# Two graph layers on eight cores: three more weight tiles made early, stored and read back

## The chip, the cores and the metric

The kernel runs on the 8 cores of one Trainium2 chip. One launch does all; every core computes 1250 of the 10000 output rows. The metric is the time on the device in microseconds (us), of the slowest core.

## The reference

```python
h = item_feat @ W_item.T + b_item                 # layer 1
x1 = layernorm(x + relu(adj @ h + x @ W_user.T + b_user))
msg = x1 @ W + B                                  # layer 2
sens = exp(-(1/adj - 1)**2 / (2 * 0.5 * 0.5))
weights = where(adj < 1.0, sens, 0.0)
out = layernorm(x1 + weights @ msg)
```

x is 10000 x 128, adj 10000 x 10000 with about 2% of its entries not zero, all in float32. Layer 2 needs x1 of all 10000 nodes, and each core computes layer 1 for all of them rather than exchange it.

## The kernel before, in words

Each core turns the nodes so that its own 1250 come last, and holds the node rows in 79 tiles of up to 128 nodes: tiles 0 to 63 and 64 to 68 (four full ones and one of 46, padded to 48) are the others', 69 to 78 its own. Layer 1 goes over the columns of adj in nine blocks: blocks 0 to 7 of 1024 nodes, block 8 of 558 (the nodes of tiles 64 to 68). In a block the stream units pass all 79 tiles, two per unit (2048 columns), in block 8 three (1674 columns). Between the stream units stand 79 own units: tile t against the core's own 1250 columns. All 427 units are numbered x = 0 to 426; block 8 begins at unit 391, the last own unit is 409. place_units puts the own units at positions (block, pos).

Every unit goes the same way. SyncE (SP) loads the raw part into one of 7 raw buffers as soon as the unit 7 back is multiplied (L522). ScalarE (ACT) rounds it to the high half (L664, one of 3 buffers, so it waits for the unit 3 back). VectorE (DVE) subtracts to get the low half (L827), in place of the raw. TensorE (PE) does three products: high with feat_high (L879), high with feat_low (L883), low with feat_high (L888). A product "low x" below is that of unit x on DVE, "high x" on ACT.

Layer 2 uses the same own parts. A use of a tile's raw part makes its weights: a mask on DVE (w_mask, L822), then on ACT a log (w_log, L657), exp(-log) (w_invert, L653), a square of (1/a - 1), which goes to ACT (w_act_square, L649) where the use's index u is odd and it is no reread, and to DVE (w_dve_square, L811) else, and a last exp (w_exp, L641 or L644). Each takes 1250 columns. With the use at unit x the stages are put at x, x+2, x+3, x+3 or x+4, and x+5; near the end at x, x+1, x+2, x+2, x+3. Then "apply" multiplies the weights with the tile's message (L923, 2 + 2 + 2 matmuls into three banks). The message exists only once layer 1 of the tile's nodes is done: for tiles 0 to 63 a block later, for 64 to 78 only at the end of block 8.

So the 15 last tiles can't be used straight away. Their own units stand in blocks 0 to 7, and there are two ways for their weights:

- STORED: made at their own unit ("early"), stored to a DRAM tensor by GpSimd (POOL, L578) and, when all units are loaded, read into raw buffers by SP (L532). Tiles 74 to 78, at units 10, 31, 51, 159, 258.
- REREAD: the own unit serves layer 1 alone; the raw part is loaded a second time by POOL five units ahead (w_reload, L581) and the weights are made in block 8, at units 410, 412, ... 426, and the last one at 427 (past the last unit). Tiles 69 to 73 and 64 to 68.

Three buffers (weights) take turns for the weights; in block 8 the feature tables of tiles that are done with serve as further ones (over). place_stages gives each use the buffer that has been free longest.

Each engine runs one program in a fixed order: for x = 0, 1, 2, ... it goes through the stages that are put at x, then through unit x itself. On ACT the order in x is: sums (L612), rstd0, own_sums (L629), own_rstd0, w_exp, w_act_square, w_invert, w_log, high. On DVE: add, stats (L749), rstd, message (L779), own_add (L786), own_stats (L708), own_rstd (with x_own, L794), own_message (L803), w_dve_square, w_mask, low. On PE: the unit, features, user (L902, once per block, 20 units in; the trace has one per block), own_user, apply, turn (transposes), product, own_turn, own_product, own_in. Layer 1 of the core's own nodes ends at unit 409: own_sums at 412, own_turn 413, own_stats 416, own_rstd 417, own_message 420. At x = 427 and after come the sums of block 8, its norm and messages, and the applies of tile 73 (427), 74 to 78 (428), 64 to 68 (429), then a last norm (L976, L708, L839) and the output.

Of the kernel before, what the change touches and what calls it, by code (L numbers as in the profile page):

```python
# [12 lines left out]
class Plan:  # L13
# [50 lines left out]

    def place_units(self):
        direct = self.FIRST_LAST
        self.REREAD = list(range(self.FIRST_OWN, self.FIRST_OWN + 5)) + list(range(direct, self.FIRST_OWN))
        self.STORED = list(range(self.FIRST_OWN + 5, self.TILES))
        early, again = list(self.STORED), list(self.REREAD)
        after = {}  # L70

        def own_unit(b, pos, t):
            after.setdefault((b, pos), []).append(t)

        last = self.BLOCKS - 1
        for pos in (10, 28):
            own_unit(0, pos, early.pop(0))
        for pos in (16, 22, 34):
            own_unit(0, pos, again.pop(0))
        for b in range(1, last):  # L80
            own_unit(b, 6 if b == 1 else 13, (early if b in (1, 3, 5) else again).pop(0))
        for b in (2, 4, 6):
            own_unit(b, 28, again.pop(0))
        assert not early and not again
        slots = [(1, pos) for pos in (9, 13, 17, 21, 25, 29, 33, 38)]
        slots += [(b, pos) for b in range(2, last - 1) for pos in (5, 10, 15, 20, 25, 30, 35, 40)]
        slots += [(last - 1, pos) for pos in (5, 10, 15, 19, 23, 27, 31, 35)]
        slots += [(last, pos) for pos in (1, 3, 5, 7, 8, 9, 10, 11)]
        assert len(slots) == direct
        for t, (b, pos) in enumerate(slots):  # L90
            own_unit(b, pos, t)

        self.units = []
        self.block_start, self.block_end, self.unit_at = [], [], {}
        for b in range(self.BLOCKS):
            most = 2 if b < last else 3
            t, pos = 0, 0
            self.block_start.append(len(self.units))
            while t < self.TILES:
                held = 1  # L100
                while held < most and t + held < self.TILES and self.PAD[t + held] == self.PAD[t]:
                    held += 1
                self.units.append((b, list(range(t, t + held))))
                end = len(self.units) - 1
                t, pos = t + held, pos + 1
                self.unit_at[b, pos] = end
                self.units += [(None, [own]) for own in after.pop((b, pos), [])]
            self.block_end.append(end)
        assert not after
        self.UNITS = len(self.units)  # L110
        self.unit_of_own = {tiles[0]: x for x, (b, tiles) in enumerate(self.units) if b is None}
        self.first_own_unit = min(self.unit_of_own.values())
        self.last_own_unit = max(self.unit_of_own.values())

        self.offset, at = [], 0
        for b, tiles in self.units:
            self.offset.append(at)
            at += sum(self.PAD[t] for t in tiles) * (self.OWN if b is None else self.WIDTH[b])
        self.ADJ = at
# [896 lines left out]
```

## Time and profile before

| | us |
|---|---|
| runs shown | 1390.26, 1384.16, 1381.18; median 1384.16 |
| profiled execution, own time | 1378.6 |
| its span, slowest core (4) | 1376.6 |
| spans of the cores 0 to 7 | 1370.4, 1372.7, 1372.8, 1368.2, 1376.6, 1370.6, 1374.1, 1374.2 |
| outside the span | 2.0 |

The span goes from the first to the last instruction of a core. The profile is of one execution; the median is of three others. Busy times count an engine's instructions; a window's first number is its length, and PEclk is the granted TensorE clock, 1.00 being 2.4 GHz.

### The profile page before, as it was taken

What the parts mean: (1) busy time and instruction counts of PE and PEld (TensorE: products, weight loads), DVE (VectorE), ACT (ScalarE), POOL (GpSimd) and SP (SyncE); (2) the same over time, 40 slices, a digit from 0 to 9 for tenths busy, and PEclk for the clock granted to TensorE, in tenths of its full rate; (3) what the DMA queues carried; (4) which work ended last, traced back from release to release, by engine and by line L of the source; (5) the groups of instructions that cost most, each with busy time, mean ns of one, the idle gap of its engine ahead of it and who ended that gap; (6) DMA issues with size and microseconds to landing.
All of it is one profiled execution on the core that took longest, in us unless ns stands there. A gap on an engine that the chain in (4) does not pass through costs nothing.

```text
span 1376.6 us, 14894 instructions; the slowest of 8 cores (1368.2 to 1376.6 us)
## 1 busy us (share of the span) xinstructions
PE 1328.8 (97%) x5920; PEld 1045.6 (76%) x5920; DVE 1148.6 (83%) x994; ACT 1066.0 (77%) x782; POOL 23.3 (2%) x49
## 2 busy tenths in 40 slices
PE   6899989999999999999999999999999999999996
PEld 5667777777877777777777777778777777788883
DVE  4778889888888899888988898889888988888974
ACT  3656777887878888888878888888788888889852
POOL 1000000000000000000000000000000000000000
PEclk9999999999999999999999999999999999999998
DMA  9999999999999999999989999999989999878840
GB/s 251 329 318 338 321 334 322 326 305 332 330 320 319 325 347 318 345 320 341 335 313 312 344 330 333 328 332 337 329 298 323 339 334 335 297 262 287 295 149 19
DMA packets 68869, 425.87 MB, mean 309 GB/s; under 512 B 7918, under 2 KB 9808, under 8 KB 28864
## 3 DMA queue, kind: packets, MB, share of 16 engines
q1 hardware_dynamic: 63440, 406.07, 87.5%
q0 software_dynamic: 4784, 18.66, 4.4%
q8 instruction: 47, 0.77, 0.2%
q10 hardware_dynamic: 576, 0.20, 0.2%
q14 instruction: 22, 0.18, 0.0%
HBM read 421.05 MB, written 3.84 MB: 309 GB/s over the span
## 4 chain that ended last, share of the span: by engine, by line
PE 84%; DMA 8%; DVE 4%; ACT 2%; issue 1%; SPq 0%; DVEq 0%; ACTq 0%
PE stream L879 20%; PE stream L888 20%; PE stream L883 20%; PE second_own L923 10%; DMA raw<-adj 8%; PE first_own L888 3%; PE first_own L879 3%; PE first_own L883 2%; PE both_own L923 2%; DVE low L827 2%; ACT high L664 1%; PE spare L946 1%; PE stream L902 1%; PE both_own L888 1%; PE both_own L883 1%
## 5 line engine op out<-in xcount | busy, mean ns | idle before, releaser
L827 DVE TENSOR_TENSOR low<-raw,high 128x2048 fp32r<-128x2048 f32 (+2 forms) x427 | 884.2, 2082 | 186.3 <-ACT high L664 185.2
L664 ACT ACTIVATE high<-raw 128x2048 fp32r<-128x2048 f32 (+2 forms) x427 | 742.8, 1744 | 248.7 <-PE stream L888 168.7
L879 PE MATMUL stream<-high,feat_high 128*128 128x512 f32 (+4 forms) x1422 | 390.0, 397 | 19.5 <-ACT high L664 12.3
L888 PE MATMUL stream<-low,feat_high 128*128 128x512 f32 (+4 forms) x1422 | 371.0, 384 | 6.5 <-DVE low L827 6.4
L883 PE MATMUL stream<-high,feat_low 128*128 128x512 f32 (+4 forms) x1422 | 369.2, 382 | 0.0
L879 PEld LDWEIGHTS stream<-high,feat_high 128*128 128x128 f32 (+2 forms) x1422 | 257.0, 190 | 75.3 <-ACT high L664 21.0
L888 PEld LDWEIGHTS stream<-low,feat_high 128*128 128x128 f32 (+2 forms) x1422 | 259.5, 189 | 65.7 <-DVE low L827 16.2
L883 PEld LDWEIGHTS stream<-high,feat_low 128*128 128x128 f32 (+2 forms) x1422 | 261.8, 189 | 52.2
L923 PE MATMUL second_own<-weights,msg 128*128 128x512 f32 x256 | 120.8, 594 | 0.0
L822 DVE SCALAR_TENSOR_TENSOR weights<-raw 128x1250 f32<-128x1250 f32 x66 | 95.9, 1453 | 0.0
L657 ACT ACTIVATE weights<-weights 128x1250 f32<-128x1250 f32 x69 | 85.2, 1235 | 2.3 <-DVE weights L822 2.1
L653 ACT ACTIVATE weights<-weights 128x1250 f32<-128x1250 f32 x69 | 85.1, 1233 | 0.0
L923 PEld LDWEIGHTS second_own<-weights,msg 128*128 128x128 f32 x256 | 45.4, 189 | 34.0 <-issue 30.8
L888 PE MATMUL first_own<-low,feat_high 128*128 128x512 f32 (+2 forms) x158 | 50.5, 401 | 5.5 <-DVE low L827 5.4
L811 DVE SCALAR_TENSOR_TENSOR weights<-weights 128x1250 f32<-128x1250 f32 x36 | 52.3, 1453 | 0.9 <-ACT weights L653 0.9
L879 PE MATMUL first_own<-high,feat_high 128*128 128x512 f32 (+2 forms) x158 | 52.9, 416 | 0.0
L883 PE MATMUL first_own<-high,feat_low 128*128 128x512 f32 (+2 forms) x158 | 50.0, 398 | 0.0
L923 PEld LDWEIGHTS both_own<-weights,msg 128*128 128x128 f32 x128 | 24.3, 190 | 30.6 <-issue 30.6
L644 ACT ACTIVATE weights<-weights 128x1250 f32<-128x1250 f32 x36 | 44.5, 1236 | 0.9 <-DVE weights L811 0.9
L641 ACT ACTIVATE weights<-weights 128x1250 f32<-128x1250 f32 x33 | 40.7, 1234 | 0.0
L649 ACT ACTIVATE weights<-weights 128x1250 f32<-128x1250 f32 x33 | 40.7, 1232 | 0.0
L923 PE MATMUL both_own<-weights,msg 128*128 128x226 f32 x128 | 34.9, 354 | 0.0
(134 smaller groups left out, 626.5 us busy)
## 6 DMA issues: line engine op xcount, KB each, us to landing
raw<-adj SPq DMA_DIRECT2D x312, 1024.0 KB, 9.4
raw<-adj SPq DMA_DIRECT2D x78, 625.0 KB, 8.5
raw<-adj SPq DMA_DIRECT2D x25, 837.0 KB, 6.9
x_blk<-x_t POOLq DMA_DIRECT2D x8, 512.0 KB, 10.6
over<-adj POOLq DMA_DIRECT2D x6, 625.0 KB, 11.1
early_weights<-weights POOLq DMA_DIRECT2D x5, 625.0 KB, 10.7
raw<-early_weights SPq DMA_DIRECT2D x5, 625.0 KB, 3.9
y<-item_t POOLq DMA_DIRECT2D x10, 256.0 KB, 8.9
```

The source lines that it names most:

```text
L641: nc.scalar.activation(w, w, ACT.Exp, scale=-2.0).then_inc(weighted, 1)
L644: nc.scalar.activation(w, w, ACT.Exp, bias=-2.0, scale=-2.0).then_inc(weighted, 1)
L653: nc.scalar.activation(w, w, ACT.Exp, scale=-1.0).then_inc(inverted, 1)
L657: nc.scalar.activation(w, w, ACT.Ln, bias=TINY).then_inc(logged, 1)
L664: nc.scalar.activation(high[x % HALVES][0:rows, 0:cols], raw[x % RAW][0:rows, 0:cols], ACT.Copy).then_inc(high_ready, 1)
L811: nc.vector.scalar_tensor_tensor(w, w, 2.0, w, ALU.subtract, ALU.mult).then_inc(dve_squared, 1)
L822: nc.vector.scalar_tensor_tensor(w, r, 1.0, r, ALU.is_lt, ALU.mult).then_inc(masked, 1)
L827: nc.vector.tensor_tensor(low[x % RAW][0:rows, 0:cols], raw[x % RAW][0:rows, 0:cols], f32(high[x % HALVES][0:rows, 0:cols]), ALU.subtract) ...
L879: nc.tensor.matmul(acc, feat_high[0:TILE[t], t, :], move_high[0:TILE[t], i * wide_all + at:i * wide_all + at + wide], start=starts and i = ...
L883: nc.tensor.matmul(acc, feat_low[0:TILE[t], t, :], move_high[0:TILE[t], i * wide_all + at:i * wide_all + at + wide], start=False, stop=Fal ...
L888: last = nc.tensor.matmul(acc, feat_high[0:TILE[t], t, :], move_low[0:TILE[t], i * wide_all + at:i * wide_all + at + wide], start=False, s ...
L923: last = nc.tensor.matmul(sums_own(2, j), message(t), w[0:TILE[t], at:at + wide], start=i == 0 and j < 2, stop=i == TILES - 1, skip_group_ ...
```

## The change

Two lists and the rule of what is made where are changed. Tiles 66, 67 and 68 are STORED now, with 74 to 78; REREAD are 69 to 73, 64 and 65. In blocks 1 to 6 the own unit at position 6 or 13 is of a STORED tile now, where it was so in blocks 1, 3 and 5 alone. So the early makings are at units 10, 31, 51, 109, 159, 208, 258 and 307, the rereads are used at 410, 412, ... 420 and 427, and which tile's own unit stands at which of the 15 places changes. The DRAM tensor has eight places instead of five.

```diff
         direct = self.FIRST_LAST
-        self.REREAD = list(range(self.FIRST_OWN, self.FIRST_OWN + 5)) + list(range(direct, self.FIRST_OWN))
-        self.STORED = list(range(self.FIRST_OWN + 5, self.TILES))
+        self.REREAD = list(range(self.FIRST_OWN, self.FIRST_OWN + 5)) + list(range(direct, direct + 2))
+        self.STORED = list(range(self.FIRST_OWN + 5, self.TILES)) + list(range(direct + 2, self.FIRST_OWN))
         early, again = list(self.STORED), list(self.REREAD)
...
         for b in range(1, last):
-            own_unit(b, 6 if b == 1 else 13, (early if b in (1, 3, 5) else again).pop(0))
+            own_unit(b, 6 if b == 1 else 13, (early if b < last - 1 else again).pop(0))
         for b in (2, 4, 6):
             own_unit(b, 28, again.pop(0))
```

## Rows read from the trace of the kernel before

**Rows 1.** The page: header and the line of PE in its first part.

```profile
span 1376.6 us, 14894 instructions; the slowest of 8 cores (1368.2 to 1376.6 us)
...
PE 1328.8 (97%) x5920; PEld 1045.6 (76%) x5920; DVE 1148.6 (83%) x994; ACT 1066.0 (77%) x782; POOL 23.3 (2%) x49
```

**Rows 2.** Windows of core 4: length, busy us by engine, clock, DMA share, GB/s.

```profile
393.52:540.34 146.82, 146.82 (x642) 115.89 (x641) 128.96 (x101) 122.64 (x88) 1.06 (x2) 1.00 0.97 325
...
977.22:1124.40 147.18, 147.18 (x641) 115.79 (x641) 126.76 (x99) 119.46 (x85) 1.06 (x2) 1.00 0.95 324
...
1288.00:1317.00 29.00, 26.37 (x167) 24.74 (x166) 28.70 (x59) 21.14 (x20) 2.39 (x5) 0.94 0.75 242
1317.00:1363.40 46.40, 46.40 (x195) 30.79 (x195) 24.23 (x42) 22.82 (x24) 0.00 (x0) 1.00 0.21 68
```

**Rows 3.** Windows of core 4, three stretches of 30 us, same columns.

```profile
780.00:810.00 30.00, 30.00 (x136) 23.86 (x135) 29.71 (x40) 24.02 (x19) 0.00 (x0) 1.00 1.00 352
390.00:420.00 30.00, 30.00 (x128) 23.59 (x127) 25.08 (x13) 22.80 (x16) 0.00 (x0) 1.00 0.93 315
990.00:1020.00 30.00, 30.00 (x131) 23.71 (x130) 24.57 (x13) 24.80 (x17) 0.00 (x0) 1.00 0.88 294
```

**Rows 4.** Waits of core 4 from 977.22 to 1124.40: total us, times, longest.

```profile
ACT high L664 <- DMA raw<-adj: 6.5, 3, 3.5
```

**Rows 5.** Groups by line and shape: count, then busy us, mean ns.

```profile
L822 DVE SCALAR_TENSOR_TENSOR weights<-raw 128x1250 f32<-128x1250 f32 x66 | 95.9, 1453 | 0.0
L657 ACT ACTIVATE weights<-weights 128x1250 f32<-128x1250 f32 x69 | 85.2, 1235 | 2.3 <-DVE weights L822 2.1
```

**Rows 6.** The page: DMA issues, KB of each, us to landing.

```profile
early_weights<-weights POOLq DMA_DIRECT2D x5, 625.0 KB, 10.7
raw<-early_weights SPq DMA_DIRECT2D x5, 625.0 KB, 3.9
```

**Rows 7.** Chain of waits, where block 8 begins: start us, us, what.

```profile
1226.41 1.45 DVE weights L811
...
1229.23 1.38 DVE low L827
```

**Rows 8.** Timeline of PE there, same columns; brackets: idle before, releaser.

```profile
1230.66 0.84 PE L888 MATMUL first_own<-low,feat_high 128*128 128x512 f32 x2 [1.93 <-DVE low L827]
```

**Rows 9.** Windows, two of core 4, then the same two of core 7.

```profile
1124.40:1275.06 150.66, 147.78 (x716) 120.50 (x716) 127.82 (x106) 128.79 (x103) 3.16 (x6) 0.99 0.87 298
1228.00:1238.00 10.00, 8.07 (x45) 7.57 (x44) 9.90 (x12) 8.65 (x7) 0.00 (x0) 0.83 0.58 196
...
1124.15:1273.35 149.20, 146.35 (x716) 119.00 (x716) 127.97 (x106) 129.13 (x103) 3.16 (x6) 1.00 0.91 301
1228.00:1238.00 10.00, 8.09 (x55) 7.57 (x54) 9.90 (x13) 9.88 (x9) 0.40 (x1) 1.00 0.72 237
```

**Rows 10.** Timeline of DVE in block 8: start us, us, line, operation.

```profile
1273.86 1.46 DVE L811 SCALAR_TENSOR_TENSOR weights<-weights 128x1250 f32<-128x1250 f32 x1 [0.68 <-ACT weights L653]
...
1286.62 1.90 DVE L827 TENSOR_TENSOR low<-raw,high 128x1674 fp32r<-128x1674 f32 x1
...
1316.73 1.45 DVE L822 SCALAR_TENSOR_TENSOR weights<-weights 128x1250 f32<-128x1250 f32 x1
```

**Rows 11.** Timeline of ACT in block 8, same columns.

```profile
1269.94 0.45 ACT L629 ACTIVATE y<-both_own,b_user_col 128x226 f32<-128x226 f32 x1
...
1284.99 1.59 ACT L664 ACTIVATE high<-raw 128x1674 fp32r<-128x1674 f32 x1
```

**Rows 12.** Chain of waits, the end of block 8 and the tail.

```profile
1316.86 0.81 PE stream L888 x4
...
1342.05 1.91 PE second_own L923 x4
...
1354.84 1.72 PE second_own L923 x4
...
1361.13 1.91 PE second_own L923 x4
```

## The prediction

> **What bounds the kernel now.** I read the page first. TensorE (PE) is busy 97% of the span of core 4, the slowest [rows 1]. DVE stands at 83% and ACT at 77%, so work put on those two is free only where they keep ahead of PE. The windows, cut at the user product of each block, show where that holds [rows 2]. Of the five windows from 393.52 to 1124.40 us the first and the last stand there; PE is busy for the whole of all five, while DVE idles 12 to 14% and ACT 16 to 19% of them. From 1288 to 1317 the roles turn: DVE is busy 28.70 of 29.00 us and PE waits. From 1317 to 1363.4 PE is busy for all 46.40 us again, with DVE at 24.23 and ACT at 22.82. The third resource is DMA, whose share is 0.95 to 0.99 in the block windows. Only the end of block 7 has waits of ACT for a raw load: 6.5 us in three [rows 4]. The chain of waits names PE from there to the final norm, but for the two places below.
>
> **The change, part by part.** The planner's rules give this. Tiles 66, 67, 68 leave REREAD for STORED. The early makings are at units 10, 31, 51, 109, 159, 208, 258, 307; before they were at 10, 31, 51, 159, 258. No unit is added or moved in position (427 both times), so PE has the same matmuls and weight loads: 0 there.
>
> *Added in blocks 2, 4 and 6 (units 109, 208, 307).* Each making is one mask on DVE at 1453 ns, three ACT passes at 1235 ns [rows 5], and one square on either at the same price (1.45 on DVE [rows 7]). That is 3 x 1.45 = 4.4 us of masks, 9 x 1.24 = 11.1 us of ACT passes and three squares (all three odd in the new count, so ACT: 3.7 us). The nearest test is in the trace: the window 393.52 to 540.34 holds a making (unit 159) and took 146.82 us; 977.22 to 1124.40, with the same number of units and no making, took 147.18 [rows 2]. PE was 100% busy with it and without. The cover is DVE's and ACT's 18 to 30 us of idle time per block, against 1.5 and 4.9 us per making. I take 0. The bounds are 0 and, were each making's ACT passes exposed, 3 x 4.9 = 15 us; the full PE windows put it at the lower end.
>
> *The three stores.* Two of 640 KB and one of 240 KB (48 rows), 1.52 MB written. A store takes 10.7 us to land [rows 6]. It is issued 5 units after its mask, and its buffer is written again 15 units after the mask (109 to 124, 208 to 223, 307 to 322), some 45 us; DVE's wait for it stays free. POOL has only the next x load behind it, 35 units later. The stores start near 385, 680 and 970 us. The stretches there leave room: share 0.93 at 315 GB/s and 0.88 at 294, beside 352 GB/s where the share is 1.00 [rows 3]. I take 0. The most it can cost is 1.52 MB at 352 GB/s, 4.3 us, if all of it delays the loads and all of that reaches PE; nothing is to be gained.
>
> By the Trainium skill ("DMA: Bandwidth & Descriptors", section "Bandwidth") a core gets about 358 GB/s of HBM when both of a pair stream. The stretch at 352 GB/s and share 1.00 agrees with that ceiling. The rule speaks against the change, since every block already runs at 91 to 93% of it; 1.52 MB at that rate would be an estimated 4.2 us if nothing of it were hidden.
>
> *Parity.* Whether ACT or DVE squares a use goes by the parity of its index, and three more early uses ahead flip it for every use from unit 310 on. In block 8, tiles 56, 58, 60, 62 go from ACT to DVE and tiles 57, 59, 61, 63 from DVE to ACT. Here PE is not covered, in three steps:
> (a) Ahead of low 398 DVE now has the square of tile 57, 1.37 us from its start to low's queue [rows 7]; PE stood idle 1.93 us for that low part [rows 8]. The square goes to ACT: -1.37 us. Tile 56's square comes to DVE three units earlier, ahead of low 395, for which PE does not wait. On core 4 the granted clock was 0.83 from 1228 to 1238 after this idle time; on core 7 it was 1.00 after the same one [rows 9]. What the clock cost is the 1.46 us by which the stretch from the user product of block 7 to that of block 8 is longer on core 4 (150.66 us) than on core 7 (149.20) [rows 9]. With only 0.56 us idle I take it that the clock stays.
> (b) Tile 58's square now stands on DVE ahead of low 401, and tile 57's sits on ACT ahead of high 399. Walked with the old durations: PE takes low 398 at 1229.3, is done with 398 at 1230.3, the product at 1231.2, 399 at 1233.8, 400 at 1236.4, and wants low 401 at 1237.5. DVE ends low 400 at 1234.0, the four small rstd steps at 1234.7, the square of tile 58 at 1236.0, the mask of 59 at 1237.4 and low 401 at 1238.8, 1.2 us later than before. So PE waits 1.3 us at 401, and in the same way 0.9 us at 402 and 403. This gives back about 2.2 of the 2.8: 0.65 us of gain stays when unit 409 is multiplied.
> (c) Unit 409 releases own_sums on ACT at 1269.94. From there ACT runs without a break to the end of high 415 [rows 11]. Tile 63's square moves from DVE (1273.86, [rows 10]) into this queue: +1.14 us. Low 415 and with it the whole DVE stretch 1288 to 1317 come -0.65 + 1.14 = +0.5 us later on core 4.
> Bounds of the part: -2.8 us (the stall and the clock won, nothing given back), and +2.6 us (1.14, and the clock lost again for 1.46). I take +0.5.
>
> *Taken from block 8.* Three makings: 3 masks and 3 squares of DVE at 1.45 (8.7 us) and nine ACT passes (11.1 us), their uses at units 422, 424, 426. The rereads at 410 to 420 and the one at 427 stay. The first instruction that goes is the mask of unit 422, at 1316.73 us [rows 10]. It is queued behind the last low part that PE waits for; PE takes over at 1316.86 [rows 12] and is busy until the end [rows 2]. So these 20 us are taken from engines that PE covers: 0. Three rereads (1.52 MB) go and three reads of stored weights come, also 0 in bytes.
>
> *The tail.* The ten applies from 1342.05 on are back to back [rows 12]. Tile 66 and 67 are loaded once units 425 and 426 are multiplied (about 1333 and 1338), 68 once tile 74 is applied (about 1344); with 3.9 us to land [rows 6] all are there by 1349. The first of them is due at 1357. The one left that is made late is now tile 65, mask at unit 427. Its mask starts after the y add near 1339.6, and its last pass ends near 1349. It is due at 1354.84 [rows 12]. 5 us of slack, 0.
>
> **Sum.** 0 + 0 + 0.5 + 0 + 0: span 1376.6 to 1377.1 us, the execution 1378.6 to 1379.1. The median of the runs shown is 1384.16, 5.6 us above the profiled execution, and they spread from 1381.18 to 1390.26. I carry the difference over: 1384.7 us. A measurement of this kernel can tell about 1% (14 us) from no change.
>
> **Rivals.**
> *A, slower: the stores meet a full DMA.* Place: 385, 680 and 970 us, and block 7 after it. For it: shares of 0.95 and more, and three waits for raw loads already [rows 2, 4]. Against: the stretches in question are the emptier ones [rows 3], and the stores at 532 and 824 left their windows full. It decides where a raw part lands later than PE's own backlog; the price is 4.3 us plus one clock loss of 1.46: 1384.2 + 5.8 = 1390.
> *B, faster: step (a) wins and (b) and (c) give nothing back.* For it: the 1.93 us idle and the clock loss are real [rows 8, 9]. Against: ACT's queue after 1269.94 has no gap [rows 11]. 1384.2 - 2.8 = 1381.4.
> *C, faster: the 20 us taken from block 8 count.* For it: DVE is the bound for 29 us just before. Against: all of it lies behind 1316.73 [rows 10]. If one mask and one square stood ahead of that point: -2.9, 1381.3.
> *D: it doesn't do what it says*, because a store or a slot of the planner makes DVE wait, several us each: 1390.
>
> **How the numbers follow.** Forecast 0.62, A 0.13, B 0.12, C 0.08, D 0.05. All of these lie within 1% (1370.3 to 1398.0), and only a mishap larger than those priced leaves it: faster 0.02, same 0.94, slower 0.04. The range takes in the bounds of (a) to (c), -2.8 to +2.6, most of A, and some 2 us on either side for the scatter of a median of such runs: 1379.5 to 1390.0.
>
> **What would show it.** Right: PE still 100% busy in the windows of blocks 3 to 7; the idle before low 398 down to about 0.6 us with the clock at 1.00; new short waits of PE at units 401 to 403; ACT's square (L649) of tile 63 between own_sums and high 415; DVE again nearly full for some 29 us after 1288; ten applies back to back at the end, with no wait for raw. Wrong: PE idle in blocks 2, 4, 6 with a wait for raw behind it (A), a DVE stretch that is shorter than 28 us (C), an earlier start of it (B).

## The result and the profile after

The changed kernel takes 1389.05 us (median of 20 runs, 1383.37 to 1407.01) beside 1383.40 us of the kernel before (20 runs). The ratio is 1.0033, with a 95% interval of 1.0018 to 1.0049: slower by a third of a per cent, 4.6 us of 1383. The forecast was +0.5 us. Two of the 20 runs (1405.3 and 1407.01) fell in a slower state, in which the cores of one die show a lower granted clock; they are left out of the ratio, and without them the median is 1388.0.

The page of the changed kernel, its slowest core (2), with the DMA issues of part 6 (KB of each, median us to landing):

```profile
span 1388.5 us, 14900 instructions; the slowest of 8 cores (1372.5 to 1388.5 us)
...
PE 1331.2 (96%) x5920; PEld 1041.4 (75%) x5920; DVE 1145.7 (83%) x992; ACT 1072.2 (77%) x784; POOL 23.5 (2%) x49
...
raw<-adj SPq DMA_DIRECT2D x312, 1024.0 KB, 13.2
...
early_weights<-weights POOLq DMA_DIRECT2D x7, 625.0 KB, 11.1
raw<-early_weights SPq DMA_DIRECT2D x7, 625.0 KB, 4.4
```

Beside [rows 1] DVE and ACT are nearly unchanged in sum; what stands out is the raw loads. They land in 13.2 us. The same line on the page of before:

```profile
raw<-adj SPq DMA_DIRECT2D x312, 1024.0 KB, 9.4
```

A raw part is loaded when the unit 7 back is multiplied and wanted when the unit 3 back is, so four units lie between; at 146.82 us for 50 units [rows 2] that is 11.7 us, an estimate. A load that lands in 9.4 us is early, one in 13.2 us is late. The windows of core 2, cut at the user products as in [rows 2]:

```profile
core 2: us, PE busy (x) PEld busy (x) DVE busy (x) ACT busy (x) POOL busy (x), PEclk, DMA share, GB/s
396.10:542.83 146.73, 146.73 (x641) 115.88 (x641) 128.19 (x100) 122.81 (x88) 1.07 (x2) 1.00 1.00 328
542.83:689.97 147.14, 146.38 (x632) 114.10 (x632) 127.20 (x99) 122.47 (x88) 1.07 (x2) 1.00 1.00 329
689.97:839.16 149.19, 148.01 (x641) 115.63 (x641) 128.85 (x100) 123.54 (x88) 1.07 (x2) 1.00 1.00 329
839.16:985.47 146.31, 145.89 (x633) 114.40 (x632) 127.90 (x100) 123.95 (x88) 1.05 (x2) 1.00 0.99 326
985.47:1134.63 149.16, 148.08 (x641) 115.63 (x641) 125.53 (x98) 118.41 (x84) 1.12 (x2) 1.00 0.98 324
```

Before, the five windows of core 4 were 146.8, 145.0, 146.8, 145.1 and 147.2. From the second on they are longer, by 2.1, 2.4, 1.3 and 2.0 us, together 7.7 us, and PE is no longer busy for all of them, the sign that the prediction had named for rival A; the DMA share is 0.98 to 1.00. The granted clock is 1.00 throughout. Who ACT waits for changed sides between 540 and 832 us. First the changed kernel (total us, times, longest), then core 4 of the kernel before in the same stretch, where no wait for a raw load stands at all:

```profile
core 2 of [0, 1, 2, 3, 4, 5, 6, 7], span 1388.5 us
...
ACT high L664 <- DMA raw<-adj: 45.2, 45, 2.7
...
ACT high L664 <- PE stream L888: 2.6, 3, 1.7
```

```profile
ACT high L664 <- PE stream L888: 47.3, 44, 2.4
```

By itself this wait proves little: how much it changes from one execution to the next is shown at the end of the stores' experiments.

The first added store is issued on this core at 387.90 us, 8 us ahead of the user product of block 2. The 20 us from there on core 2, first of the changed kernel, then of the kernel before, where they begin at 381.90:

```profile
387.90:407.90 20.00, 20.00 (x87) 15.69 (x86) 17.64 (x10) 16.18 (x11) 0.54 (x1) 1.00 1.00 301
```

```profile
381.90:401.90 20.00, 20.00 (x87) 15.70 (x86) 15.93 (x8) 15.78 (x11) 0.00 (x0) 1.00 0.98 333
```

The 16 engines are nearly full in both, but with the store they move 301 GB/s instead of 333. Core 2 is among the clearer ones: over all eight cores the mean of these 20 us is 309 GB/s (301 to 317) beside 323 (311 to 334) before, and at the second store 315 beside 328. So in the mean of the cores 6.2 MB are moved instead of 6.5 at the first store, with its 0.64 MB among them: the raw loads lose about 0.9 MB of passage for 0.64 MB written.

Not all of core 2's 11.9 us over the slowest core before (4) is the change's. It passed the user product of block 1, ahead of the first added making, at 247.0 us, 2.5 us later than core 4 and 5.9 us later than core 2 in the profile of before, with the same program up to there: executions differ by that much in the part that loads bound. Core 0 of the same execution had 5.5 us of waits for raw loads in the last of the five windows and none in the four ahead of it, and took 1372.5 us.

Block 8 is the second part. Timeline of PE on core 0 of the changed kernel, with the idle time and its releaser in brackets, and the window around the first of the idle times (clock in the third column from the end):

```profile
1225.28 0.72 PE L888 MATMUL first_own<-low,feat_high 128*128 128x512 f32 x2 [0.58 <-DVE low L827]
...
1234.90 0.73 PE L888 MATMUL first_own<-low,feat_high 128*128 128x512 f32 x2 [1.56 <-DVE low L827]
...
1237.75 1.10 PE L888 MATMUL stream<-low,feat_high 128*128 128x384 f32 x6 [0.32 <-DVE low L827]
```

```profile
1223.00:1233.00 10.00, 9.42 (x62) 8.77 (x62) 8.77 (x10) 9.72 (x10) 0.54 (x1) 1.00 0.86 258
```

The 1.93 us of [rows 8] are 0.58 now and the clock stays at 1.00, where core 0 had 0.83 in this window before. New are 1.56 and 0.32 us at units 401 and 402. Then ACT on the same core, from own_sums (L629) past the square of tile 63 (L649), new in this queue, to high 415:

```profile
1265.68 0.45 ACT L629 ACTIVATE y<-both_own,b_user_col 128x226 f32<-128x226 f32 x1
...
1272.08 1.24 ACT L649 ACTIVATE weights<-weights 128x1250 f32<-128x1250 f32 x1
...
1281.88 1.59 ACT L664 ACTIVATE high<-raw 128x1674 fp32r<-128x1674 f32 x1
```

From own_sums to the start of high 415 it is 16.20 us, and 15.05 before [rows 11]. The tail is as it was: from the apply of tile 74 to that of 68 19.09 us, and 19.08 before [rows 12].

```profile
1338.77 1.91 PE second_own L923 x4
...
1357.86 1.91 PE second_own L923 x4
```

### The profile page after: what moved, and what is told of

The parts are those of the page before. It is cut to its first block, busy times and chain, and to the rows that moved or that the text cites. A ratio compares the mean times of both kernels' runs of the same rounds, so it can differ in the third digit from the quotient of the medians.

```text
span 1388.5 us, 14900 instructions; the slowest of 8 cores (1372.5 to 1388.5 us)
## 1 busy us (share of the span) xinstructions
PE 1331.2 (96%) x5920; PEld 1041.4 (75%) x5920; DVE 1145.7 (83%) x992; ACT 1072.2 (77%) x784; POOL 23.5 (2%) x49
## 4 chain that ended last, share of the span: by engine, by line
PE 71%; DMA 15%; DVE 6%; ACT 5%; issue 3%; SPq 0%; DVEq 0%; ACTq 0%
PE stream L888 17%; PE stream L879 17%; PE stream L883 16%; DMA raw<-adj 15%; PE second_own L923 8%; DVE low L827 3%; ACT high L664 3%; PE first_own L888 2%; PE first_own L879 2%; PE first_own L883 2%; PE both_own L923 2%; PE stream L902 1%; PE spare L946 1%; DVE weights L822 1%; PE both_own L888 1%
## 5 line engine op out<-in xcount | busy, mean ns | idle before, releaser
L664 ACT ACTIVATE high<-raw 128x2048 fp32r<-128x2048 f32 (+2 forms) x427 | 743.7, 1747 | 247.0 <-DMA raw<-adj 176.6
L888 PE MATMUL stream<-low,feat_high 128*128 128x512 f32 (+4 forms) x1422 | 372.9, 385 | 10.2 <-DVE low L827 10.1
L879 PEld LDWEIGHTS stream<-high,feat_high 128*128 128x128 f32 (+2 forms) x1422 | 256.3, 190 | 79.2 <-ACT high L664 26.2
L822 DVE SCALAR_TENSOR_TENSOR weights<-raw 128x1250 f32<-128x1250 f32 x69 | 100.3, 1454 | 0.0
L657 ACT ACTIVATE weights<-weights 128x1250 f32<-128x1250 f32 x72 | 89.0, 1236 | 3.5 <-DVE weights L822 3.2
L653 ACT ACTIVATE weights<-weights 128x1250 f32<-128x1250 f32 x72 | 89.0, 1236 | 0.0
L888 PE MATMUL first_own<-low,feat_high 128*128 128x512 f32 (+1 forms) x158 | 51.3, 406 | 8.5 <-DVE low L827 8.5
L811 DVE SCALAR_TENSOR_TENSOR weights<-weights 128x1250 f32<-128x1250 f32 x38 | 55.3, 1455 | 1.2 <-ACT weights L653 1.2
L879 PE MATMUL first_own<-high,feat_high 128*128 128x512 f32 (+1 forms) x158 | 52.7, 415 | 0.0
L883 PE MATMUL first_own<-high,feat_low 128*128 128x512 f32 (+1 forms) x158 | 50.2, 399 | 0.0
L644 ACT ACTIVATE weights<-weights 128x1250 f32<-128x1250 f32 x38 | 47.0, 1237 | 2.6 <-DVE weights L811 2.5
L649 ACT ACTIVATE weights<-weights 128x1250 f32<-128x1250 f32 (+1 forms) x34 | 42.0, 1235 | 0.0
L641 ACT ACTIVATE weights<-weights 128x1250 f32<-128x1250 f32 (+1 forms) x34 | 42.0, 1234 | 0.0
L888 PEld LDWEIGHTS first_own<-low,feat_high 128*128 128x128 f32 (+1 forms) x158 | 23.6, 189 | 15.9 <-DVE low L827 13.0
## 6 DMA issues: line engine op xcount, KB each, us to landing
raw<-adj SPq DMA_DIRECT2D x312, 1024.0 KB, 13.2
```

The source lines that it names most:

```text
L641: nc.scalar.activation(w, w, ACT.Exp, scale=-2.0).then_inc(weighted, 1)
L644: nc.scalar.activation(w, w, ACT.Exp, bias=-2.0, scale=-2.0).then_inc(weighted, 1)
L653: nc.scalar.activation(w, w, ACT.Exp, scale=-1.0).then_inc(inverted, 1)
L657: nc.scalar.activation(w, w, ACT.Ln, bias=TINY).then_inc(logged, 1)
L664: nc.scalar.activation(high[x % HALVES][0:rows, 0:cols], raw[x % RAW][0:rows, 0:cols], ACT.Copy).then_inc(high_ready, 1)
L811: nc.vector.scalar_tensor_tensor(w, w, 2.0, w, ALU.subtract, ALU.mult).then_inc(dve_squared, 1)
```

## The experiments

Twelve kernels ran, each timed beside the kernel before on the same chip. All ratios are to the kernel before. In the cuts of code, `...` stands for further lines of the edit that are left out.

**The control.** The changed kernel once more.

> The changed kernel again, as the control for the runs beside it. Its first measurement gave 1.0033 of before. Theory S (the three added stores, of 1.52 MB, delay the raw loads in blocks 3 to 7): 1.003, and waits of ACT for raw loads from 393 us on, on most cores. Rival T (where the larger DRAM tensor puts the data): the same here. Rival P (the parity of the squares and the queue of ACT in block 8): the same here, but the excess would lie after 1124 us of the trace.

1.0029 (1.0011 to 1.0048), raw loads landing in 13.4 us. The difference is there again. Over the 12 runs the fastest of the eight cores took 1373.2 us in the mean, and 1372.9 in the runs of before; the slowest took 1386.0 and 1381.5. So the change mostly widens the spread between cores, and the slowest is what counts.

**A larger tensor alone.**

```diff
-    w_dram = nc.dram_tensor("early_weights", (len(pl.STORED), P, OWN), F32, kind="Internal").ap()
+    w_dram = nc.dram_tensor("early_weights", (8, P, OWN), F32, kind="Internal").ap()
```

> The kernel before, with the DRAM tensor early_weights of eight places instead of five and nothing else. S: 1.000 of before, no waits of ACT for raw loads from 393 to 977 us. T: 1.003. P: 1.000.

1.0008 (0.9996 to 1.0019), not told from 1. Where the tensor lies doesn't explain 1.003. But the waits that I expected to be absent are there, on core 0 from 540 to 832 us:

```profile
core 0 of [0, 1, 2, 3, 4, 5, 6, 7], span 1381.3 us
...
ACT high L664 <- PE stream L888: 26.3, 26, 1.6
ACT high L664 <- DMA raw<-adj: 21.8, 20, 3.3
```

The raw loads land in 11.5 us here. With the loads and stores of the kernel before, too, there are executions in which the loads are on the edge; the one profile of before happened to be an easy one.

**The stores cut to 16 rows**, in the changed kernel.

```diff
...
+                        rows = 16 if x in (114, 213, 312) else pl.PAD[t]
-                        pool.dma_start(w_dram[pl.STORED.index(t), 0:pl.PAD[t], :], weights_of(u))
+                        pool.dma_start(w_dram[pl.STORED.index(t), 0:rows, :], weights_of(u)[0:rows, :])
```

> The changed kernel with the stores at units 114, 213 and 312 cut to 16 of their rows (80 KB each instead of 640, 640 and 240), all waits and all ACT and DVE work kept; tiles 77, 66 and 68 get the stored weights of tiles 74, 75 and 76 instead of their own. S: 1.000 to 1.001, waits for raw loads in blocks 3 to 6 back to nearly none. T and P: 1.003 as the changed kernel.

This kernel leaves out the rest of three tiles' weights, so its output is not that of the reference. 1.0016 (0.9997 to 1.0035): between the theories, inconclusive by itself, as the new parity is still in it.

**Three more stores on the kernel before.** They copy weights that are there anyway; no making is added, the parity and block 8 are as before.

```diff
...
+                    elif u in EXTRA:
+                        pool.wait_ge(weighted, u + 1)
+                        rows = 48 if u == EXTRA[2] else P
+                        pool.dma_start(w_extra[EXTRA.index(u), 0:rows, :], weights_of(u)[0:rows, :]).then_inc(extra_stored, 16)
```

> The kernel before, with three further stores by POOL of 640, 640 and 240 KB (copies of the weights of the uses at units 105, 204 and 303, to a tensor that nothing reads), no added making, old parity and old block 8. S: 1.003, with the waits of the changed kernel. T: 1.003 too, if a further tensor moves the data. P: 1.000.

1.0033 (1.0020 to 1.0046), as expected by S (the theory that the added stores delay the raw loads): the stores alone make a difference of the size of the whole change. Waits on its slowest core, 540 to 832 us:

```profile
core 7 of [0, 1, 2, 3, 4, 5, 6, 7], span 1386.5 us
...
ACT high L673 <- DMA raw<-adj: 45.0, 44, 3.2
...
ACT high L673 <- PE stream L897: 3.2, 4, 1.4
```

**The parity alone**, on the kernel before.

```diff
-        self.act_squares = [kind != "reread" and u % 2 == 1 for u, (kind, _, _) in enumerate(self.uses)]
+        self.act_squares = [kind != "reread" and (u + (x >= 310)) % 2 == 1 for u, (kind, _, x) in enumerate(self.uses)]
```

> The kernel before with the squares of ACT and DVE exchanged for every use from unit 310 on, as the change does, and nothing else. By the walk of the prediction (P): the stretch from the user product of block 8 to the turn of block 8 grows from 65.0 to 66.2 us, the stretch ahead of it becomes about the same on all cores, the ratio is 1.0005 to 1.0015. If the whole excess of the changed kernel came from here it would be 1.003.

1.0009 (1.0000 to 1.0018). Two windows of core 0, from the user product of block 7 to that of block 8 and from there to block 8's turn; then the second one of the kernel before, core 4:

```profile
1121.52:1271.93 150.41, 146.97 (x716) 118.96 (x715) 127.87 (x106) 128.34 (x103) 3.16 (x6) 1.00 0.93 306
1271.93:1338.09 66.16, 62.61 (x350) 52.70 (x349) 54.21 (x76) 47.98 (x44) 2.60 (x5) 0.97 0.67 214
```

```profile
1274.90:1340.10 65.20, 62.57 (x351) 52.67 (x350) 55.71 (x78) 46.86 (x43) 2.60 (x5) 0.97 0.68 227
```

The last stretch is 0.96 us longer. The one ahead is 150.41 us, to be held against 150.66 and 149.20 in [rows 9]. That makes +0.7 us on a core that had lost its clock there before and +2.2 us on one that hadn't. The other cores show the same: 150.4 us on all eight, and some 66.2 us for the last stretch, beside 65.2 on all eight before. Where the time goes is seen from the starts of the low products. Units 401 and 402 on core 0 of this kernel, then on core 7 before, which had kept its clock:

```profile
1236.20 0.72 PE L888 MATMUL first_own<-low,feat_high 128*128 128x512 f32 x2 [1.58 <-DVE low L827]
...
1239.04 1.10 PE L888 MATMUL stream<-low,feat_high 128*128 128x384 f32 x6 [0.32 <-DVE low L827]
```

```profile
1238.31 0.63 PE L888 MATMUL first_own<-low,feat_high 128*128 128x512 f32 x2
...
1240.59 1.02 PE L888 MATMUL stream<-low,feat_high 128*128 128x384 f32 x6
```

Counted from the user product of block 7 (1121.52 and 1123.99), PE starts low 398 at 105.1 us instead of 106.4, low 401 at 114.7 instead of 114.3, low 402 at 117.5 instead of 116.6, and low 403 at 120.3 instead of 119.1. The lead of 1.4 us is used up at 401 (1.7 us given back), and 402 and 403 cost 0.9 us more; what remains are the 1.2 us between 150.41 and 149.20.

**The changed kernel with the old parity.** The same line, on the changed kernel.

> The changed kernel with the squares from unit 310 on given to the engine that had them before. Stores alone at fault (S): the last stretch is back at 65.0 us, 1.002 of before. Parity alone at fault: 1.000.

1.0029 (1.0011 to 1.0046). The last stretch is back, and the ratio is not:

```profile
1280.23:1345.44 65.21, 62.57 (x350) 52.66 (x349) 51.12 (x75) 42.50 (x38) 1.06 (x2) 0.97 0.65 215
```

**Every added store twice**, on the changed kernel.

```diff
...
+                        if x in (114, 213, 312):
+                            pool.dma_start(w_again[pl.STORED.index(t), 0:pl.PAD[t], :], weights_of(u)).then_inc(stored_again, 16)
```

> The changed kernel with each of the three added stores issued twice, the second to a tensor that nothing reads (1.52 MB more). S, with the price growing with the bytes: 1.005 to 1.007, and waits of ACT for raw loads of some 20 us in each of blocks 3 to 6 on most cores. If the stores are hidden: 1.003, as the changed kernel.

1.0098 (1.0085 to 1.0111), more than expected: the second 1.52 MB cost twice what the first did, about 9 us to 4. Here the fastest core is late too, at 1376.0 us in the mean, beside 1373.4 before. A reading that fits, and that no run tests by itself: the first stores are partly taken up by what margin a core has left, and the second ones find none.

**Loads instead of stores**, on the kernel before, of the same size.

```diff
...
+                if x in EXTRA_AT:
+                    u = EXTRA[EXTRA_AT.index(x)]
+                    rows = 48 if u == EXTRA[2] else P
+                    pool.wait_ge(applied, apply_of[pl.uses[u][1]] + 1)
+                    at = pl.offset[pl.uses[u][2]]
+                    pool.dma_start(weights_of(u)[0:rows, :], adj[at:at + rows * OWN].rearrange("(p n) -> p n", p=rows)).then_inc(extra_stored, 16)
```

> The kernel before with three further loads by POOL of 640, 640 and 240 KB (own raw parts, into weight buffers that are free then, used by nothing) at units 112, 211 and 310, where the run with extra stores has stores. If any 1.52 MB cost the same: 1.003. If a write costs more than a read: 1.001 or less.

1.0009 (1.0000 to 1.0018), beside 1.0020 to 1.0046 for the three more stores: the intervals just miss each other. Those stores began 11 to 14 us earlier, though (in the mean of the cores at 374, 669 and 961 us, the loads at 388, 680 and 972). The added stores of the changed kernel stand within 2 us of these loads, and with the old parity it took 1.0029 (1.0011 to 1.0046), which overlaps. So that a written byte cost more here than a read one is likely, and not beyond doubt. Loads are not free either; on the slowest core, 540 to 832 us:

```profile
core 5 of [0, 1, 2, 3, 4, 5, 6, 7], span 1383.5 us
...
ACT high L675 <- DMA raw<-adj: 35.9, 35, 2.4
ACT high L675 <- PE stream L899: 12.1, 14, 1.5
```

**The stores from ACT's queue**, in the changed kernel with the old parity.

```diff
...
+                    if x in (114, 213, 312) and pl.uses[u][0] == "early":
+                        act.wait_ge(weighted, u + 1)
+                        act.dma_start(w_dram[pl.STORED.index(t), 0:pl.PAD[t], :], w).then_inc(act_stored, 16)
```

> The changed kernel with the old parity, and with the three added stores issued from ACT's queue instead of POOL's. If the written bytes are what costs (S): 1.003 as with POOL's queue. If it is the way POOL's queue stores: 1.000 to 1.001, and fewer waits for raw loads.

1.0022 (1.0005 to 1.0040), slower than the kernel before with POOL out of it; whether a little better than POOL's 1.0029 can't be told.

**The makings alone**: the changed kernel, old parity, stores of 16 rows.

> The changed kernel with the old parity and the three added stores cut to 16 rows; what is left of the change is the makings in blocks 2, 4 and 6 and the shorter block 8. Tiles 77, 66 and 68 get the stored weights of tiles 74, 75 and 76 instead of their own. S, with makings and tail hidden as the prediction has it: 1.000, last stretch 65.0 to 65.2 us. If the makings cost: 1.001 or more.

This kernel, too, leaves out most of three tiles' weights. 1.0000 (0.9989 to 1.0011). The slowest core, 540 to 832 us, waits mostly for PE again:

```profile
core 6 of [0, 1, 2, 3, 4, 5, 6, 7], span 1380.5 us
...
ACT high L665 <- PE stream L889: 38.5, 36, 2.3
...
ACT high L665 <- DMA raw<-adj: 6.4, 5, 2.4
```

Three makings more in blocks 2, 4 and 6 and three fewer in block 8 are worth nothing that can be told: the interval is 1.5 us wide on either side.

**The same wait on all eight cores.** The slowest core of one execution is a narrow view. ACT's waits for raw loads from 540 to 832 us, as the mean of the eight cores of each profiled execution, in us:

| | us |
|---|---|
| no bytes added: before, parity alone, larger tensor, and the two moves of squares below | 0.1, 4.5, 8.7, 13.1, 19.7 |
| stores of 16 rows: makings alone, changed kernel | 5.2, 17.1 |
| extra loads | 16.6 |
| stores of 1.52 MB: three more stores, control, old parity, ACT's queue, changed kernel | 22.2, 23.2, 24.7, 26.2, 29.8 |
| every added store twice | 40.1 |

The last four kernels of the first line differ from the kernel before only behind 832 us, or in the size of a tensor, and still have 4.5 to 19.7 us where it had 0.1. So one such wait, or one landing time (9.4 us before, 10.7 to 12.3 us on the slowest cores of these four), doesn't tell two kernels apart. The order of the groups agrees with the ratios, and the ratios, of many runs each, carry the argument.

**Two moves of squares**, from what the profile of block 8 showed. First, on the kernel before, the squares of three rereads leave DVE for ACT:

```diff
-        self.act_squares = [kind != "reread" and u % 2 == 1 for u, (kind, _, _) in enumerate(self.uses)]
+        self.act_squares = [x in (414, 416, 418) if kind == "reread" else u % 2 == 1 for u, (kind, _, x) in enumerate(self.uses)]
```

> The kernel before with the squares of the rereads at units 414, 416 and 418 on ACT instead of DVE. DVE is the bound from 1288 to 1317 us and ACT idles 8 us there, so three squares of 1.37 us leave the bound: the last stretch goes from 65.0 to between 61.5 and 63.5 us, ratio 0.997 to 0.999. If DVE isn't the bound there: 65.0 and 1.000.

0.9973 (0.9961 to 0.9986), faster. Two windows of core 3: the last stretch, and the 29 us that DVE bound before [rows 2]:

```profile
1279.79:1341.68 61.89, 60.79 (x351) 51.10 (x350) 51.81 (x75) 49.80 (x46) 2.60 (x5) 1.00 0.73 241
1293.00:1322.00 29.00, 27.90 (x183) 25.53 (x182) 27.73 (x58) 26.43 (x25) 2.28 (x5) 1.00 0.84 274
```

65.20 us are 61.89; PE is busy 27.90 of 29.00 instead of 26.37, at a clock of 1.00 instead of 0.94. Then the square of tile 57 as well:

```diff
-        self.act_squares = [x in (414, 416, 418) if kind == "reread" else u % 2 == 1 for u, (kind, _, x) in enumerate(self.uses)]
+        self.act_squares = [x in (414, 416, 418) if kind == "reread" else u % 2 == 1 or x == 395 for u, (kind, _, x) in enumerate(self.uses)]
```

> The last kernel with the square of tile 57 (unit 395) on ACT too. By step (a) of the prediction alone the stretch before the user product of block 8 falls from 149.2 or 150.7 to 148 us or less; by (b) part of it is given back at units 401 to 403. Ratio 0.996 to 0.999.

0.9962 (0.9947 to 0.9977), 1378.15 us: it beats both kernels. The two stretches on core 2, and PE on core 0 at units 398 and 401:

```profile
1131.64:1280.68 149.04, 146.96 (x717) 118.98 (x715) 126.49 (x105) 129.63 (x104) 3.16 (x6) 1.00 0.93 302
1280.68:1342.56 61.88, 60.78 (x350) 51.09 (x349) 51.82 (x75) 49.79 (x46) 2.60 (x5) 1.00 0.75 244
```

```profile
1226.95 0.73 PE L888 MATMUL first_own<-low,feat_high 128*128 128x512 f32 x2 [0.57 <-DVE low L827]
...
1235.20 0.74 PE L888 MATMUL first_own<-low,feat_high 128*128 128x512 f32 x2 [0.21 <-DVE low L827]
```

The first stretch is 149.04 us on this core, and 149.0 to 149.1 on the other seven, where it was 149.2 on four cores and 150.7 on four. The expected 148 us were not reached: counted as above, PE starts low 398 at 105.0 us on this core, low 401 at 113.3, 402 at 116.1 and 403 at 118.9, so of the lead of 1.4 us on core 7 before 0.2 are left behind unit 403. But the clock is at 1.00 on all eight cores.

## Why the prediction was right and wrong

The measured 1389.05 us lie in the range, and the change moved the time by less than 1%. The time is in the range because the range took in most of rival A; the sum itself was some 4 us short. The step that failed is the one under "The three stores": "I take 0". It cost 0.29% in the run with the old parity, 4.0 us, and 0.33% in the run that had nothing but the stores; the bound of 4.3 us that stood beside it was the size. With it the order of the cases was wrong: rival A held, without its clock loss, and had 0.13.

What misled it were two readings. The 30 us stretches with shares of 0.93 and 0.88 [rows 3] were taken for room at the stores. But they say nothing of the stretches around them, and on cores 0 and 2 the stores came at 381 and 388, 673 and 682, 965 and 977 us, ahead of those stretches; for the store near 680 no emptier stretch had been read at all. At shares of 0.95 to 0.99 in the block windows little idle time is left in which a delay could be made good; on core 2 of the changed kernel the raw loads landed in 12 to 15 us (medians) in every stretch read from 410 to 1120 us. And "PE 100% busy" was read as cover, where it only says that the margin wasn't used up on this core in this execution. Other cores of the same profile showed less: from 977 to 1124 us cores 0, 1 and 7 waited 10.1 to 11.5 us for raw loads, core 4 6.5, and on cores 6 and 7 that block took 0.8 to 0.9 us more. The run with nothing but a larger tensor had 21.8 us of waits on its slowest core where the profile of before had none on its own.

The page "DMA: Bandwidth & Descriptors" of the Trainium skill (section "Bandwidth"), weighed there, pointed the right way. The estimate worked out from its figure was 4.2 us; the stores took 4.0. That the byte count comes out so well is partly chance: a second set of the same bytes took 9 us, and the same bytes as loads 1.2.

The makings and the part taken from block 8: right at 0 together, shown by the run with the makings alone (1.0000); they weren't tried one by one. The tail: right, 19.09 us beside 19.08.

The parity: right in its mechanism, its terms a little off. (a) 0.56 us of idle time forecast, 0.55 to 0.58 measured, and the clock was kept. (b) 1.3 us given back at unit 401 forecast and 1.7 measured by the starts; 0.9 us at 402 and 403 forecast and 0.9 measured. Of the 0.65 us of gain that were to stay on a core like core 4, 0.25 stayed at the user product. (c) +1.14 us on ACT's queue forecast, 1.15 measured; the last stretch grew by 0.96. The net for such a core is +0.7 us where +0.5 was forecast. What the sum left out is the other four cores, which hadn't lost the clock: +2.2 us. All eight together gave 1.0009, 1.2 us.

Rival C fell by its "against": what the change takes stands behind 1316.73. Squares of DVE that stand ahead of that point are worth 0.27% when they go to ACT, as the run with the reread squares shows; the change took none of these. Rival B did not hold, as (b) and (c) gave back what the forecast had them give back. And of D nothing is seen: the makings with the planner's new slots took 1.0000.

4.0 us for the stores and 1.2 for the parity make 5.2, beside 4.6 measured. The intervals are 2.4 us wide on either side of the first, 1.2 of the second and some 2 of the third.

Open: whether a written byte always costs more than a read one, and why. The trace shows fewer bytes moved at a full share, not what fills the time. Stores at other times, or in smaller pieces, were not tried.

## What to carry to other kernels

Where the DMA share is near full for hundreds of us (here 0.95 to 0.99), don't count on added bytes to hide in a short stretch of lower share; compare the landing time of the loads with the time that the buffers give (here 9.4 us in one execution and 11.5 in another with the same loads and stores, against 11.7), not the busy share of the engine behind them. One profile is one execution: look at all cores, and at a second execution, before a wait is called absent or put down to a change. And where work goes to one of two engines by parity, an insertion far ahead flips all that follows; place the few operations of a bounded stretch by hand, which gave 0.9962 here.

## What the hardware showed that was not expected

1.52 MB of stores, added where the 16 DMA engines were full, cost 1.0033 (1.0020 to 1.0046), and 1.52 MB of loads some 12 us later in each place 1.0009 (1.0000 to 1.0018). In the 20 us from the first added store on, the engines moved 309 GB/s in the mean of eight cores, at shares of 0.99 to 1.01, and 323 in the same part of the program without it. Issued from ACT's queue the stores were about as dear (1.0022).

After the same 1.9 us of idle time TensorE fell to 1.2 GHz for part of the next 10 us on four cores (0, 2, 4 and 5; granted clock 0.83) and stayed at 2.4 GHz on the other four (1.00) [rows 9]; after 0.6 us of it, and after 1.6 us at unit 401, it read 1.00 on all eight cores of the changed kernel and of the run with the parity alone.
